# Edge features on TensorE: two float32r table pieces, masks 1024 wide made by two engines, free placement of the slots

## The diff under test

The q table is kept in SBUF as two float32r pieces instead of three bf16 pieces: ScalarE copies the high piece from the q that is in PSUM anyway, and VectorE subtracts it for the low one; the second computation of q is gone. TensorE fetches two slots at a time, in 15 groups placed at slots 10 + 95 g / 7, so 30 slots instead of 24. A mask is 1024 edges wide and float32r. Of the 49 masks of a group VectorE makes 22 in one operation; ScalarE makes 27 in two passes, an fp8 mark and its widening. The ring holds 4 masks instead of 14, and the gathers use one ring of 14 slots instead of two buffers of 8. VectorE instead of ScalarE copies the result of a group out of PSUM, and normalises all the first 8 slots. The edge loop is unrolled. Several buffers move into x's place in SBUF; x is loaded again after the last group, and b2 is added to it in the tail.

```diff
-PIECES = 3
-RING = 14
-PE_LOOPS = LOOPS - 2
+PIECES = 2
+HOTS = 4
+MARKS = 3
+RING = 14
+GW = 2
+GE = GW * G * P
+GROUPS = 15
+PE_SLOT = tuple(10 + 95 * g // 7 for g in range(GROUPS))
+DVE_TILES = tuple(t for t in range(NT) if t % 9 in (0, 2, 4, 6))
...
-        pieces = sb("pieces", [P, PIECES, NT, D], BF16)
-        hots = sb("hots", [P, RING, GE], F8)
+        pieces = sb("pieces", [P, PIECES, NT, D], F32R)
+        hots = sb("hots", [P, HOTS, GE], F32R)
...
+                        for c in range(NTG):
+                            sp.dma_start(xs[:, c * TG:(c + 1) * TG, :], x_tiles[:, c * TG:(c + 1) * TG, :]
+                                         ).then_inc(x_back[c], 16)
...
+                nc.scalar.copy(pieces[:, 0, g * TG:(g + 1) * TG, :], ps_g).then_inc(high_made, 1)
...
-                    nc.scalar.activation(hots[:, n % RING, :], src_b[:, i % 2, :], ACT.Abs_reciprocal_sqrt,
-                                         bias=hot_bias[:, t:t + 1], scale=STEEP, saturate=False).then_inc(hot_made, 1)
+            def mark(i):
+                g, t = i // NA, ACT_TILES[i % NA]
+                act.wait_ge(floats_made, g + 1)
+                if i >= MARKS:
+                    act.wait_ge(act_hot, i - MARKS + 1)
+                nc.scalar.activation(marks[:, i % MARKS, :], src_f[:, g % 2, :], ACT.Abs_reciprocal_sqrt,
+                                     bias=hot_bias[:, t:t + 1], scale=STEEP, saturate=False).then_inc(mark_made, 1)
+            def widen(i):
+                n = i // NA * NT + ACT_TILES[i % NA]
+                act.wait_ge(mark_made, i + 1)
+                if n >= HOTS:
+                    act.wait_ge(hot_used, n - HOTS + 1)
+                nc.scalar.activation(hots[:, n % HOTS, :], marks[:, i % MARKS, :], ACT.Copy,
+                                     scale=1.0 / ONE).then_inc(act_hot, 1)
...
+            def low_piece(g):
+                dve.wait_ge(high_made, g + 1)
+                nc.vector.tensor_tensor(pieces[:, 1, g * TG:(g + 1) * TG, :],
+                                        ps_q[g % 2][:, 0:TG * D].rearrange("p (t f) -> p t f", f=D),
+                                        pieces[:, 0, g * TG:(g + 1) * TG, :].bitcast(F32), ALU.subtract
+                                        ).then_inc(low_made, 1)
+            def hot(g, i):
+                t = DVE_TILES[i]
+                n = g * NT + t
+                dve.wait_ge(floats_made, g + 1)
+                if n >= HOTS:
+                    dve.wait_ge(hot_used, n - HOTS + 1)
+                nc.vector.tensor_scalar(hots[:, n % HOTS, :], src_f[:, g % 2, :], node_id[:, t:t + 1], None,
+                                        ALU.is_equal).then_inc(dve_hot, 1)
...
+            for k in range(NSLOT):
+                if k + 1 in PE_SLOT:
+                    g = PE_SLOT.index(k + 1) + 1
+                    if g < GROUPS:
+                        for i in range(DVE_FIRST):
+                            hot(g, i)
+                    keep_columns(g - 1)
+                    if g < GROUPS:
+                        hot(g, DVE_FIRST)
+                edge_slot(k)
+                if k < RAW:
+                    for i in RAW_HOTS[k]:
+                        hot(0, i)
+                for after, tiles in DVE_AFTER:
+                    if k - after in PE_SLOT and PE_SLOT.index(k - after) + 1 < GROUPS:
+                        for i in tiles:
+                            hot(PE_SLOT.index(k - after) + 1, i)
...
+            for g in range(NTG):
+                add_b2(g)
...
-                    for k in range(PIECES):
-                        last = nc.tensor.matmul(ps_acc[i % 2], pieces[:, k, t, :], hots[:, n % RING, :],
-                                                start=t == 0 and k == 0, stop=t == NT - 1 and k == PIECES - 1)
+                    for m in range(PIECES):
+                        for h in range(GW):
+                            last = nc.tensor.matmul(ps_acc[g % 2][:, h, :], pieces[:, m, t, :],
+                                                    hots[:, n % HOTS, h * HALF:(h + 1) * HALF],
+                                                    start=t == 0 and m == 0, stop=t == NT - 1 and m == PIECES - 1)
                     last.then_inc(hot_used, 1)
```

More of the change, by code:

```diff
@@ L25 @@
 F8 = mybir.dt.float8e4
+F32R = mybir.dt.float32r
 BF16 = mybir.dt.bfloat16
@@ L44 @@
 HB = CH // 2
-COUNT_LOOPS = NC // 3
-PS = 6
-GE = G * P
-RING = 14
-PIECES = 3
-TURN_AT = 3
[L51 to L54, removed]
-PE_LOOPS = LOOPS - 2
[L56 to L59, removed]
-P_PARTS = -(-NT // G)
-P_AT = ((2, (20, 26, 32, 38, 44)), (3, (6, 12, 18, 24, 30, 36, 42)), (4, (6,)))
-P_AFTER = ((2, (3, 4, 5, 6, 7)), (3, (0, 1, 2, 3, 4, 5, 6)), (4, (0,)))
+GW = 2
+GE = GW * G * P
+HALF = G * P
+GROUPS = 15
+PE_SLOT = tuple(10 + 95 * g // 7 for g in range(GROUPS))
+BY_PE = {k + h: (g, h) for g, k in enumerate(PE_SLOT) for h in range(GW)}
+POOLED = tuple(k for k in range(NSLOT) if k not in BY_PE)
+PLACE = {k: q for q, k in enumerate(POOLED)}
+HOTS = 4
+MARKS = 3
+PIECES = 2
+DVE_TILES = tuple(t for t in range(NT) if t % 9 in (0, 2, 4, 6))
+ACT_TILES = tuple(t for t in range(NT) if t not in DVE_TILES)
+ND = len(DVE_TILES)
+NA = len(ACT_TILES)
+DVE_FIRST = 2
+DVE_AFTER = ((-1, (3,)), (0, (4,)), (1, (5, 6)), (2, (7, 8)), (3, (9, 10)), (4, (11, 12)), (5, (13, 14)), (6, (15, 16)),
+             (7, (17, 18)), (8, (19, 20)), (9, (21,)))
+RAW_HOTS = ((13,), (14,), (15,), (16, 17), (18,), (19, 20), (21,), ())
+TURN_AT = 3
+FLOAT_AT = 12
+RAW_STD_AT = 8
+RAW_TURN_AT = tuple(18 + 3 * s for s in range(RAW))
+RAW_BANKS = (2, 3, 6)
+P_PARTS = -(-NT // G)
+P_TILES = (6, 11, 15, 20, 24, 29, 33)
+P_AT = {(1 + k // 7, P_TILES[k % 7]): k for k in range(P_PARTS)}
+P_AFTER = {PE_SLOT[k // 7] + 1 + k % 7: k for k in range(P_PARTS)}
+ENDS_AFTER = PE_SLOT[1] + 8
+STARTS_AFTER = PE_SLOT[1] + 9
+ROW_AT = (5, 14, 23, 32, 41)
+ROW_GROUP = 3
+COUNT_AFTER = {PE_SLOT[ROW_GROUP - 1 + c // 5] + 2 * (c % 5): c for c in range(NC)}
+SEL_GROUP = ROW_GROUP + -(-NC // 5)
+SEL_AT = 10
+SEL_AFTER = PE_SLOT[SEL_GROUP - 1] + 5
 ONE = 2.0 ** -6
@@ L143, in build @@
         rstd = sb("rstd", [P, NT])
[L144 to L147, removed]
+        raw_stats = raw[:, 0:6 * RAW_COLS].rearrange("p (c k) -> p c k", k=6)
+        raw_sums = raw[:, 6 * RAW_COLS:8 * RAW_COLS].rearrange("p (c k) -> p c k", k=2)
+        raw_diff, raw_var, raw_std, raw_rstd, raw_shift = [raw[:, k * RAW_COLS:(k + 1) * RAW_COLS] for k in range(8, 13)]
         shift = sb("shift", [P, NT])
@@ L209, in build @@
         b2_added = sem("b2_added")
[L210 to L214, removed]
+        high_made = sem("high_made")
+        low_made = sem("low_made")
+        floats_made = sem("floats_made")
+        mark_made = sem("mark_made")
+        act_hot = sem("act_hot")
+        dve_hot = sem("dve_hot")
+        x_back = [sem(f"x_back{g}") for g in range(NTG)]
         in_psum = sem("in_psum")
         before_in = sem("before_in")
-        before_copied = sem("before_copied")
-        rise_made = sem("rise_made")
-        rise_split = sem("rise_split")
         src_b_in = [sem(f"src_b_in{i}") for i in range(2)]
         node_made = sem("node_made")
-        hot_made = sem("hot_made")
         hot_used = sem("hot_used")
@@ L231, in build @@
         src_first = sem("src_first")
-        raw_in = [sem(f"raw_in{i}") for i in range(SLOTS)]
+        raw_in = [sem(f"raw_in{i}") for i in range(RAW)]
         raw_step = sem("raw_step")
@@ L250, in build @@
         edge_step = sem("edge_step")
-        gathered = [[sem(f"gathered{b}_{i}") for i in range(SLOTS)] for b in range(2)]
+        gathered = [sem(f"gathered{i}") for i in range(RING)]
         last_gathered = [sem(f"last_gathered{j}") for j in range(G)]
-        m_stored = [sem(f"m_stored{i}") for i in range(SLOTS)]
+        m_stored = [sem(f"m_stored{i}") for i in range(RUNS)]
         cmask_spread = sem("cmask_spread")
@@ L332, in _ @@
             sp.dma_start(w2[:, :], W2).then_inc(tail_weights_in, 16)
[L334 to L350, removed]
+            for k in range(NSLOT):
+                sp.wait_ge(edge_step, OPS * (k + 1))
+                sp.dma_start(m_rows[:, k * G:(k + 1) * G, :], runm[:, k % RUNS, :, :]).then_inc(m_stored[k % RUNS], 16)
+                if k in BY_PE and BY_PE[k][1] == GW - 1:
+                    g = BY_PE[k][0]
+                    if g + 2 < GROUPS:
+                        sp.wait_ge(mark_made, (g + 1) * NA)
+                        sp.wait_ge(dve_hot, (g + 1) * ND)
+                        load_columns(g + 2)
+                    if g == GROUPS - 1:
+                        sp.wait_ge(qe_made, GW * GROUPS)
+                        sp.wait_ge(row_counted, NC)
+                        sp.wait_ge(p_taken, P_PARTS)
+                        sp.wait_ge(sel_summed, 1)
+                        for c in range(NTG):
+                            sp.dma_start(xs[:, c * TG:(c + 1) * TG, :], x_tiles[:, c * TG:(c + 1) * TG, :]
```

(219 more changed lines are left out.)

368 lines of the change are left out of this document (118 added, 250 removed).

## The program it belongs to

```python
h = maximum(layernorm(x), 0)                      # x: 6250 nodes x 128
msgs = h[dst] @ Wd + h[src] @ Ws + edge_weight[:, None] * ww + bm    # 106250 edges, sorted by dst
agg = segment_max(msgs, dst, num_segments=6250)   # 0 where a node has no edge
hidden = relu(h @ W1a + agg @ W1b + b1)
out = x + hidden @ W2 + b2
```

## Baseline

| | |
|---|---|
| median of 3 runs (lowest, highest) | 1018.82 us (1018.41, 1019.16) |
| profiled execution | 1019.45 us, span 1017.6 us |
| mean granted TensorE clock | 0.961 of full speed |
| busy: TensorE, ScalarE, GpSimd, VectorE | 92%, 84%, 73%, 63% of the span |
| gathers of q rows by GpSimd | 704 |
| mask matmuls | 3528 of 512 columns |

### Its profile

The page is one execution under the profiler, slowest core; times in us unless marked ns, Lnnn a source line. Parts: engine busy times, 40 slices in busy tenths (PEclk is TensorE's granted clock), DMA queues, the critical chain, the costliest instruction groups (busy, mean ns, idle before and its releaser), DMA issues.

```text
span 1017.6 us, 17092 instructions
## 1 busy us (share of the span) xinstructions
PE 938.3 (92%) x4664; PEld 485.1 (48%) x4664; DVE 636.5 (63%) x2222; ACT 854.7 (84%) x1363; POOL 746.5 (73%) x803
## 2 busy tenths in 40 slices
PE   7638989999999999999999999999999999990786
PEld 6636445544444444444444444444444444440554
DVE  7647983575466656736766576368565864458575
ACT  6528998899999999999999999999999999975122
POOL 6776777777777777777777777777777777773674
PEclk9758999999999999999999999999999999995799
DMA  7613343343344434433434344334343434343233
GB/s 257 197 54 109 125 148 101 107 148 114 98 133 122 129 106 137 135 97 114 147 117 125 105 147 123 108 117 145 106 126 115 147 117 124 105 137 122 63 104 98
DMA packets 65077, 125.32 MB, mean 123 GB/s; under 512 B 17728, under 2 KB 18880, under 8 KB 64976
## 3 DMA queue, kind: packets, MB, share of 16 engines
q1 hardware_dynamic: 39424, 72.55, 19.8%
q0 software_dynamic: 25120, 51.50, 19.4%
q10 hardware_dynamic: 432, 0.15, 0.1%
HBM read 63.18 MB, written 60.95 MB: 122 GB/s over the span
## 4 chain that ended last, share of the span: by engine, by line
PE 81%; DVE 9%; POOL 3%; ACT 2%; issue 2%; DMA 2%; DVEq 0%; POOLq 0%; SPq 0%
PE ps L1133 71%; POOL gath L434 3%; DVE ps L824 2%; PE ps L1029 2%; PE ps L1094 2%; PE ps L1092 2%; DVE runm L834 2%; ACT hots L563 1%; PE ps L1068 1%; PE ps L1105 1%; DMA gath<-m_tab,last_i 1%; DVE stats L609 1%; PE ps L1056 1%; DVE pieces L711 1%; DVE pieces L639 1%
## 5 line engine op out<-in xcount | busy, mean ns | idle before, releaser
L416 POOL DMA_INDIRECT gath<-q_tab,src_idx x704 | 666.0, 946 | 218.2 <-issue 186.9
L563 ACT ACTIVATE hots<-src_b,hot_bias 128x512 fp8e4<-128x512 int32 x1176 | 764.2, 720 | 42.1 <-PE ps L1133 41.9
L1133 PE MATMUL ps<-hots,pieces 128*128 128x512 fp8e4 x3528 | 776.0, 379 | 0.0
L1133 PEld LDWEIGHTS ps<-hots,pieces 128*128 128x128 bf16 x3528 | 341.5, 98 | 399.5 <-ACT hots L563 0.9
L834 DVE SCALAR_TENSOR_TENSOR runm<-runm,keep,ps 128x128 f32<-128x128 f32 x832 | 283.6, 341 | 18.9
L824 DVE SCALAR_TENSOR_TENSOR ps<-ps,w_sb,gath 128x128 f32<-128x128 f32 x704 | 233.8, 354 | 28.9 <-issue 24.4
L824 DVE SCALAR_TENSOR_TENSOR ps<-ww_b,w_sb,ps 128x128 f32<-128x128 f32 x128 | 42.0, 351 | 269.1 <-PE ps L1105 262.8
L434 POOL DMA_INDIRECT gath<-m_tab,last_i x49 | 47.4, 967 | 30.2 <-DMA m_tab<-runm 15.5
L808 DVE TENSOR_SCALAR_CACHE_REDUCE aggT<-ps,node_k 128x832 bf16<-128x832 f32 x51 | 55.0, 1079 | 0.0
L584 ACT COPY aggT<-ps 128x512 f32<-128x512 f32 (+1 forms) x13 | 7.3, 561 | 40.2 <-PE ps L1174 40.2
L393 POOL DMA_INDIRECT gath<-in_x_dram,src_idx x32 | 31.1, 973 | 11.4 <-issue 9.2
(11 more groups left out here) (122 smaller groups left out, 460.5 us busy)
## 6 DMA issues: line engine op xcount, KB each, us to landing
m_tab<-runm SPq DMA_DIRECT2D x208, 256.0 KB, 2.4
gath<-q_tab,src_idx POOLq DMA_INDIRECT x704, 2.5
src_b<-in_src_pe_dram SPq DMA_DIRECT2D x24, 256.0 KB, 4.3
xs<-in_x_dram SPq DMA_DIRECT2D x7, 448.0 KB, 8.0
q_tab<-pieces SPq DMA_DIRECT2D x7, 448.0 KB, 2.7
out_dram<-xs SPq DMA_DIRECT2D x12, 256.0 KB, 2.1
gath<-m_tab,last_i POOLq DMA_INDIRECT x49, 2.5
gath<-in_x_dram,src_idx POOLq DMA_INDIRECT x32, 4.2
```

What stands on the lines that cost most here:

```text
L416: pool.indirect_dma_start(gath_2[i % 2][:, s, j, :], None, q_tab, bass.IndirectOffsetOnAxis(src_idx[:, col:col + 1], 0)).then_inc(last_gat ...
L563: nc.scalar.activation(hots[:, n % RING, :], src_b[:, i % 2, :], ACT.Abs_reciprocal_sqrt, bias=hot_bias[:, t:t + 1], scale=STEEP, saturate ...
L1133: last = nc.tensor.matmul(ps_acc[i % 2], pieces[:, k, t, :], hots[:, n % RING, :], start=t == 0 and k == 0, stop=t == NT - 1 and k == PIEC ...
```

## Forecast, written ahead of the run

ScalarE's masks were taken to bound the edge loop: start near 40 us, 840 for 15 groups, 20 for nine slots, perhaps 25 for interlocks and first group, ending near 925; tail 76 and b2 3 give 1004 us, range 960 to 1048.

## Timing with the edit

The kernel now needs 4.4% more time.

The kernel after takes 1064.5 us (median of four runs, 1062.71 to 1065.48), the one before 1018.99 in the same comparison: a ratio of 1.044, interval 1.042 to 1.046. It is 45.5 us slower, where 1004 us had been forecast.

What follows compares the result with a forecast made beforehand.

Steps and rivals of the forecast that it cites:

- GpSimd drops 24 of 704 gathers and so gains 30 us: Edge loop, GpSimd: 24 of its 704 gathers go, 30 us less work for it.
- the forecast's sentence on the other side: Edge loop: VectorE's masks wait for the ring, delaying gathers; group 60 us instead of 57, about 1045 us; slower 0.32.
- ScalarE sets the pace with 56 us a group: Edge loop, ScalarE: 27 masks in two passes with the cast make 56 us a group, 840 us for 15.
- Interlocks and the denser first group cost 25 us in all: Edge loop: interlocks through the ring of four masks and the denser first group add perhaps 25 us.
- The first mask near 40 us, and 20 us for the nine slots behind the last group: Edge loop's two ends: ScalarE begins masks near 40 us, not 91.6; nine slots behind the last group add 20 us.
- VectorE's and TensorE's work fits under ScalarE's: Edge loop, each group: VectorE's 48 us and TensorE's 43 us fit under ScalarE's 56 us.
- A VectorE mask takes 0.7 us, a float32r matmul of 512 columns as long as the old one: Edge loop: a VectorE mask about 0.7 us; a matmul the old 220 ns, twice that held unlikely.
- The tail stays, and b2 costs about 3 us there: After the edge loop: the tail stays 76 us, plus about 3 us for seven additions of b2.

## Afterwards

### Why the prediction was wrong

The cause, as the runs show it: two chains end the edge loop within 7 us of each other, and the change made both longer.

The first is the chain of masks through VectorE, ScalarE and TensorE. At each group's end VectorE's order puts two edge slots ahead of the next group's first masks, so that TensorE runs dry and ScalarE then waits for it. A group takes 59.5 us where ScalarE's own work is 54.6, and the last mask's matmul ends at 956 us instead of 918. The last group is copied out at 959 us; the nine slots behind it take 22 us when they wait for no gather (measured with half of the gathers left out), so this chain alone would end the loop at about 981 us, an estimate. The second is GpSimd: VectorE's new masks run in a fast form that holds it up, so that its 680 gathers, issued without a pause, end at 982 us instead of 930. VectorE waits 6.7 us for the last of them, and the loop ends at 987 us instead of 942.

With the chain of masks freed alone (VectorE's masks spread evenly over the slots, and the source numbers loaded two slots earlier) the kernel took 1049.9 us, 15 less. With half of the gathers left out alone it took 1055.8, 9 less. With both it took 990.4, 74 less.

The Trainium skill's page "SBUF — State Buffer", section "Who interferes with whom", says that a VectorE instruction in a two-port mode and GpSimd shut each other out for the whole instruction, that `tensor_scalar` can enter such a mode, and that its form that writes an accumulator can't. The trace agrees on the form: a gather took 1053 ns on average beside the plain masks, and 947 beside masks that also sum their output. A gather that met a plain mask took at most 1.475 us instead of 0.946, so the trace shows it held up for a part of the mask's 0.75 us.

- *GpSimd drops 24 of 704 gathers and so gains 30 us.* This step failed: GpSimd was counted as relieved, and stood in no term of the sum, though in the kernel before it already issued almost without a pause, 241 gathers in 300 us. The 24 gathers did go, but each of the 680 that are left cost 107 ns more on average (1053 against 946), 73 us in all. Against a kernel whose masks also sum their output, which leaves the fast form, the gathers' busy time is 716.3 - 643.9 = 72.4 us more, or 0.22 us for each of the 330 masks. The hold-up stood in the forecast's sentence on the other side, but with no price of its own. With the chain of masks freed and all gathers the kernel took 1049.9 us, without half of them 990.4: held up like this, GpSimd by itself keeps the time above that of before.
- *ScalarE sets the pace with 56 us a group.* The size was right: undisturbed, a mark and its widening take 1.985 us, 27 of them and the cast 54.6 us. With the chain of masks freed and half of the gathers left out ScalarE did set the pace, with 54.7 us a group and 990 us in all.
- *Interlocks and the denser first group cost 25 us in all.* This term failed too, and it is the largest miss of the sum. They cost 64: the first group took 72 us instead of 56, and the other 14 took 59.5 instead of 56, 49 us together. What lengthened the first group no run takes apart. In the others it was VectorE's order at the group's end and not its load, since VectorE was busy for only 259 of 300 us. Spreading its masks evenly cut ScalarE's wait for TensorE from 64.8 to 13.0 us, and with the source numbers loaded earlier as well a group took 55 us, until at 616 us VectorE first waited for a gather. A part of the loss is TensorE's clock, which stood at 0.50 for 65 us in all behind the waits at the groups' ends; with the chain freed and half of the gathers left out it stayed at 1.00 up to the end of the last group. No run separates the waits from the fall of the clock behind them.
- *The first mask near 40 us, and 20 us for the nine slots behind the last group.* The first masks began at 53 to 54 us, since their source numbers are loaded behind the stores of the q table. The nine slots took 28.5 us, 6.7 of them waits for gathers. The whole is 54.4 + 71.8 + 14 x 59.5 + 28.5 + 76.1 for the tail, the span of 1063.4 us.
- *On the other side: VectorE's masks wait for the ring and hold up the gathers, a group takes 60 us, and the time is 1045.* This came nearest: a group took 59.5 us. It fell 20 us short, mainly since the masks began 14 us later and the slots behind the last group took 8 us more.
- *VectorE's and TensorE's work fits under ScalarE's.* As sums this held, but with less room than the 48 and 43 us a group of the forecast: with ScalarE at full pace VectorE was busy for 285 of 300 us and TensorE for 282, 52 and 51 us of the 54.7 of a group. And with a ring of four masks the sums had to be interleaved, and a mask that stands in VectorE's queue behind two edge slots stops the two other engines.
- *A VectorE mask takes 0.7 us, a float32r matmul of 512 columns as long as the old one.* Both held: a mask took 0.76 us on average, and 24 matmuls in a row took 5.71 us, 0.24 each against 0.22 before.
- *The tail stays, and b2 costs about 3 us there.* The tail was 76.1 us against 75.6, so the 3 us did not show.

### What to carry to other kernels

Look for an engine that already issues without a pause in the kernel before, even where its busy share is only 73% and nobody waits long for it: the next bound may be there, and new work on another engine that holds it up must be priced into it. Before moving work to VectorE beside GpSimd's gathers, ask in which form the operation runs. When three engines feed a short ring, compare their order at the end of a group and not only their sums, and expect little gain from mending one of two chains that end together: here 9 and 15 us alone, 74 together.

### What the runs showed of the hardware

- A VectorE comparison from float32 to float32r in SBUF runs in a fast form: two masks of 1024 elements in a row took 1.41 us and one alone 0.75, so 0.66 us a mask, against 1.275 us when it also sums.
- A gather that met no such mask took 0.944 us on average and at most 0.956; one that met a mask took 1.162 on average and at most 1.475. Over the kernel that is 0.22 us for each mask.
- A float32r matmul of 512 columns with its own weight load costs 0.24 to 0.25 us back to back at a granted clock of 1.00 (24 in 5.71 us with the masks spread and half of the gathers left out, 12 in 2.99 in the kernel after), so the change from three bf16 pieces to two float32r pieces did shorten TensorE's work; it wasn't the limit any more.
- TensorE's granted clock fell from 1.00 to 0.50 (1.2 GHz) behind 3 us in which TensorE was busy for 0.05; the next twelve float32r matmuls took 4.59 us instead of 2.99.
